# Deformable sampling with unpadded values, two groups to a product, and the offset loads on ScalarE's queue

### Which function is being tuned?

```python
def _dcnv3_core(xp, offset, mask):        # B, H, W, C, G, K = 4, 56, 56, 256, 16, 9
    ...
    for cx, cy in ((x0, y0), (x0 + 1, y0), (x0, y0 + 1), (x0 + 1, y0 + 1)):
        wgt = (1 - jnp.abs(pxf - cx)) * (1 - jnp.abs(pyf - cy))
        valid = ((cx >= 0) & (cx < W) & (cy >= 0) & (cy < H)).astype(x.dtype)
        ...
        v = jnp.take_along_axis(xg, idx, axis=1)
        acc = acc + (wgt * valid)[..., None] * v
    mf = flat(mask)[..., None]
    out = (acc * mf).reshape(B, H * W, K, G, GC).sum(axis=2)
    return out.reshape(B, H, W, C)
...
xp = x @ w_in + b_in
mask = softmax(x1 @ w_mask + b_mask)      # over the 9 taps
y = _dcnv3_core(xp, offset, mask) @ w_out + b_out
x = x + gamma1 * _ln(y, ln1_g, ln1_b)
```

### What was edited?

The values of a column are loaded without zeros (1 KB a row in place of sixteen pieces of 64 bytes). One product takes the values of two neighbouring groups (32 rows of sums) and the band of both (2 x 56 columns); of its result only the even group's rows with the even band and the odd group's rows with the odd band are wanted. Two constant columns of zeros and ones pick them: ScalarE scales the even half into the buffer, and VectorE adds the odd half in a new step. The buffer's order changes so that both read and write along it. Rows 62 and 63 of each half now take part as well. The offsets of a column are fetched by ScalarE's queue, between its exponential and its copy of the sums. The softmax buffer has eight slots in place of four, and VectorE's second step is moved ahead of its scaling.

```diff
-        v_sb = sb("v", [P, RING, GROUPS, 2 * GC])
+        v_sb = sb("v", [P, RING, C])
+        sides = sb("sides", [P, 2])
...
-        yT = sb("yT", [P, 2, KC, PIX])
+        yT = sb("yT", [P, 2, PIX, KC])
...
+        def half_of(q, t):
+
+            return y_ps[:, q % 2, :, t * KC * SIDE:(t + 1) * KC * SIDE]
+
+        def turned(q):
+
+            return yT[:, q % 2].rearrange("p (b y) c -> p b (y c)", b=2)
...
-                    sp.dma_start(v_sb[b * APART:(b + 1) * APART, slot, :, 0:GC],
-                                 bass.AP(xp.tensor, first, [[C, APART], [GC, GROUPS], [1, GC]])).then_inc(v_ready[slot], 16)
+                    sp.dma_start(v_sb[b * APART:(b + 1) * APART, slot], bass.AP(xp.tensor, first, [[C, APART], [1, C]]))\
+                        .then_inc(v_ready[slot], 16)
...
-                    ahead = near(n, j, 5)
-                    if ahead:
-                        load_om(*ahead)
...
-            pool.memset(v_sb[:], 0.0).then_inc(emptied, 1)
...
-                wait(v, approved, g - 3)
-                v.tensor_tensor(mask[:, q % 4].rearrange("p (k g) -> p k g", g=GROUPS),
+                wait(v, approved, g - COLS + 1)
+                v.tensor_tensor(mask[:, q].rearrange("p (k g) -> p k g", g=GROUPS),
...
+            def join(g, q):
+                v.wait_ge(y_halved, g + 1)
+                v.scalar_tensor_tensor(out=turned(q), in0=half_of(q, 1), scalar=sides[:, 1:2], in1=turned(q), op0=ALU.mult,
+                                       op1=ALU.add).then_inc(y_taken, 1)
...
                     do(peak, 3)
+                    do(centre, 3)
+                    do(join, -1)
                     do(scale, -4)
-                    do(centre, 3)
                     do(add_x, -4)
...
+            def load_om(g, q):
+
+                act.wait_ge(hatted, g - 3)
+                act.wait_ge(centred, g - 3)
+                act.dma_start(om_sb[:, q % 4], omv[g]).then_inc(om_ready[q % 4], 16)
...
-                act.activation(yT[:, q % 2].rearrange("p c (b y) -> p b c y", b=2),
-                               y_ps[:, q % 2, :, 0:KC * SIDE].rearrange("p b (c y) -> p b c y", c=KC), ACT.Copy).then_inc(y_taken, 1)
+                act.activation(turned(q), half_of(q, 0), ACT.Identity, scale=sides[:, 0:1]).then_inc(y_halved, 1)
...
-                    for step, d in ((weigh, 3), (exp, 3), (take, 0), (evict, 2)):
+                    for step, d in ((weigh, 3), (exp, 3), (load_om, 5), (take, 0), (evict, 2)):
...
-                for odd in range(2):
-                    for dx in range(SPAN):
-                        for b in range(2):
-                            for s in range(P // (2 * GC)):
-                                group = c * (GROUPS // KC) + 2 * s + odd
-                                at = (2 * group - odd) * GC
-                                rows = slice(b * APART, b * APART + WIDE)
-                                ins = pe.matmul(y_ps[2 * GC * s:2 * GC * (s + 1), q % 2, b, c * SIDE:(c + 1) * SIDE],
-                                                v_cols[rows, (q + dx) % RING, at:at + 2 * GC],
-                                                band[rows, q % 2, :, dx * GROUPS + group],
-                                                start=(c == 0 and odd == 0 and dx == 0), stop=(odd == 1 and dx == SPAN - 1),
-                                                skip_group_check=True)
+                for dx in range(SPAN):
+                    for b in range(2):
+                        rows = slice(b * APART, (b + 1) * APART)
+                        for s in range(P // (2 * GC)):
+                            group = c * (GROUPS // KC) + 2 * s
+                            at = dx * GROUPS + group
+                            to = y_ps[2 * GC * s:2 * GC * (s + 1), q % 2, b, 0:2 * KC * SIDE].rearrange("p (t y c) -> p c t y", t=2, c=KC)
+                            ins = pe.matmul(to[:, c],
+                                            v_sb[rows, (q + dx) % RING, group * GC:(group + 2) * GC],
+                                            band[rows, q % 2, :, at:at + 2].rearrange("p y g -> p g y"),
+                                            start=(c == 0 and dx == 0), stop=(dx == SPAN - 1), skip_group_check=True)
...
+    given["halves"] = np.tile(np.repeat(np.eye(2, dtype=np.float32), GC, axis=0), (P // (2 * GC), 1))
```

More of the change, by code:

```diff
@@ L546, in places, with dcn_sample @@
     return np.concatenate([own, np.broadcast_to(rest, (PIX, rest.size))], 1).astype(np.float32)
-def dcn_sample(nc, xp, om, reach, sheets, far_y, x, out, w_out, b_out, gain, bias, factor, ident, place, limit=float(REACH)):
+def dcn_sample(nc, xp, om, reach, sheets, far_y, x, out, w_out, b_out, gain, bias, factor, ident, place, halves, limit=float(REACH)):
     xv = x.rearrange("(h r g j) c -> h g r (j c)", h=2, r=PIX, g=CHUNKS)
@@ L590, in dcn_sample @@
         most_g = sb("most_g", [PIX, GROUPS])
-        mask = sb("mask", [PIX, 4, KG])
+        mask = sb("mask", [PIX, COLS, KG])
         total = sb("total", [PIX, GROUPS])
@@ L643, in dcn_sample @@
         approved = sem("approved")
+        y_halved = sem("y_halved")
         y_taken = sem("y_taken")
@@ L655, in dcn_sample @@
         g_dma = sem("g_dma")
-        WLOADS = 8
+        WLOADS = 9
         BANDS = len(list(pieces()))
@@ L775, in _ @@
                              (gain_bc[:], row_bc(gain, PIX)), (bias_bc[:], row_bc(bias, PIX)), (fac_bc[:], row_bc(factor, PIX)),
-                             (reach_sb[:], reach), (place_sb[:], place)):
+                             (reach_sb[:], reach), (place_sb[:], place), (sides[:], halves)):
                 sp.dma_start(dst, src).then_inc(w_ready, 16)
@@ L779, in _ @@
                 load_om(g, g)
-            sp.wait_ge(emptied, 2)
+            sp.wait_ge(emptied, 1)
             spread_out(0, 0)
@@ L873, in general @@
                 for c in range(4):
-                    then(pool.tensor_tensor(g_w[:, c], g_w[:, c], mask[:, q % 4], ALU.mult))
+                    then(pool.tensor_tensor(g_w[:, c], g_w[:, c], mask[:, q], ALU.mult))
                 then(pool.tensor_scalar(g_low[:, 0], g_low[:, 0], float(h * WIDE + 1), float(2 * WIDE), ALU.add, ALU.mult))
@@ L911, in general @@
                         for p0 in range(0, P, PIECE):
-                            pool.dma_start(yT[p0:p0 + PIECE, q % 2, c], bass.AP(far_y.tensor, c * P + p0, [[1, PIECE], [C, PIX]]))\
+                            pool.dma_start(yT[p0:p0 + PIECE, q % 2, :, c], bass.AP(far_y.tensor, c * P + p0, [[1, PIECE], [C, PIX]]))\
                                 .then_inc(g_dma, 16)
@@ L956, in sum_up @@
                 v.wait_ge(exped, g + 1)
-                v.tensor_reduce(total[:], mask[:, q % 4].rearrange("p (k g) -> p g k", g=GROUPS), AX.X, ALU.add).then_inc(summed, 1)
+                v.tensor_reduce(total[:], mask[:, q].rearrange("p (k g) -> p g k", g=GROUPS), AX.X, ALU.add).then_inc(summed, 1)
             def invert(g, q):
@@ L965, in divide @@
                 v.wait_ge(inverted, g + 1)
-                dst = mask[:, q % 4].rearrange("p (k g) -> p k g", g=GROUPS)
+                dst = mask[:, q].rearrange("p (k g) -> p k g", g=GROUPS)
                 v.tensor_tensor(dst, dst, spread(total[:], TAPS), ALU.mult).then_inc(masked, 1)
@@ L973, in weigh @@
                 wait(v, built, (g - 1) * TAPS)
-                v.tensor_tensor(hatm[:, q % 2], hat[:, q % 2, :, KG:2 * KG], spread(mask[:, q % 4], SH), ALU.mult)\
+                v.tensor_tensor(hatm[:, q % 2], hat[:, q % 2, :, KG:2 * KG], spread(mask[:, q], SH), ALU.mult)\
                     .then_inc(weighted, 1)
@@ L1064, in _ @@
             walk(body)(v)
+            join(NCOL - 1, COLS - 1)
             for g in range(NCOL - 4, NCOL):
@@ L1091, in exp @@
                 act.wait_ge(centred, g + 1)
-                act.activation(mask[:, q % 4], mask[:, q % 4], ACT.Exp).then_inc(exped, 1)
+                act.activation(mask[:, q], mask[:, q], ACT.Exp).then_inc(exped, 1)
+            def load_om(g, q):
+                act.wait_ge(hatted, g - 3)
+                act.wait_ge(centred, g - 3)
+                act.dma_start(om_sb[:, q % 4], omv[g]).then_inc(om_ready[q % 4], 16)
             def clear(g):
@@ L1143, in project @@
                 for c in range(KC):
-                    ins = pe.matmul(o_ps[0:PIX, q % 2, 0:C], yT[:, q % 2, c], wo_sb[:, c], start=(c == 0), stop=(c == KC - 1))
+                    ins = pe.matmul(o_ps[0:PIX, q % 2, 0:C], yT[:, q % 2, :, c], wo_sb[:, c], start=(c == 0), stop=(c == KC - 1))
                 ins.then_inc(o_made, 1)
-            v_cols = v_sb[:].rearrange("p s g e -> p s (g e)")
             def column(g, q, c):
-                for odd in range(2):
-                    for dx in range(SPAN):
-                        for b in range(2):
-                            for s in range(P // (2 * GC)):
-                                group = c * (GROUPS // KC) + 2 * s + odd
-                                at = (2 * group - odd) * GC
```

(10 more changed lines are left out.)

### What does the profiler show before the change?

One profiled execution on the slowest core, in us unless ns is written; L12 is line 12 of the kernel. 1 busy time (PEld: TensorE's weight loads), 2 busy tenths in 40 slices (PEclk: granted clock), 3 DMA queues, 4 the chain that ended last, 5 costly groups with the idle time before them and its releaser, 6 DMA issues. The chain is left out here.

```text
span 7952.2 us, 229960 instructions
## 1 busy us (share of the span) xinstructions
PE 5574.4 (70%) x91858; PEld 4449.7 (56%) x91858; DVE 4618.3 (58%) x9755; ACT 3087.9 (39%) x6093; POOL 2065.4 (26%) x1847
## 2 busy tenths in 40 slices
PE   5763444444445465777776998845888888886999
PEld 3442333333333343444445997633777777775999
DVE  5774555555555556555554665312666666665666
ACT  2332323223233211555553222201666666664222
POOL 2554545555545422100110111000111111111111
PEclk7875656666656588999998999877999999998999
DMA  3226767777667622000001111355000000001111
GB/s 98 85 71 93 108 108 108 112 109 108 106 104 111 107 76 79 25 22 22 24 24 36 42 42 40 53 104 109 14 15 15 15 15 16 15 15 27 43 42 38
DMA packets 654080, 476.48 MB, mean 60 GB/s; under 512 B 487044, under 2 KB 608553, under 8 KB 643003
## 3 DMA queue, kind: packets, MB, share of 16 engines
q1 hardware_dynamic: 653307, 466.06, 30.2%
HBM read 297.07 MB, written 181.69 MB: 60 GB/s over the span
## 5 line engine op out<-in xcount | busy, mean ns | idle before, releaser
L1158 PE MATMUL sa_y_ps<-sa_band,sa_v 62*32 62x56 f32 x50176 | 805.2, 280 | 1161.1 <-issue 782.2
L1158 PEld LDWEIGHTS sa_y_ps<-sa_band,sa_v 62*32 62x32 f32 x50176 | 689.2, 132 | 1309.1 <-issue 1307.3
L812 POOL TENSOR_TENSOR sa_part<-sa_hat,sa_hatm 112x400 f32<-112x400 f32 x1008 | 1053.3, 1082 | 1001.2 <-DVE sa_hatm L974 1001.2
L985 DVE TENSOR_TENSOR sa_wt_ps<-sa_wt_ps,sa_part 112x400 f32<-112x400 f32 x1008 | 580.9, 576 | 587.6 <-ACT sa_wt_ps L1097 567.8
L1112 ACT ACTIVATE sa_yT<-sa_y_ps 128x224 f32<-128x224 f32 x112 | 40.1, 358 | 1483.4 <-PE sa_y_ps L1158 1483.4
L1548 ACT ACTIVATE m_hT<-m_hp,m_b 128x448 f32<-128x448 f32 x504 | 320.4, 636 | 751.9 <-PE m_hp L102 542.2
L100 PE MATMUL m_yp<-m_w_high,m_h_high 128*112 128x256 f32 x1792 | 506.7, 283 | 0.0
L102 PE MATMUL m_yp<-m_w_high,m_h_low 128*112 128x256 f32 x1792 | 502.9, 281 | 0.0
L101 PE MATMUL m_yp<-m_w_low,m_h_high 128*112 128x256 f32 x1792 | 502.7, 281 | 0.0
L100 PE MATMUL sp_g_ps<-sp_x_high,sp_wq_high 128*128 128x260 f32 x1176 | 403.2, 343 | 122.6 <-ACT sp_kB L2936 107.2
L2779 POOL TENSOR_TENSOR sp_rstd<-sp_mv,sp_half 128x1 f32<-128x1 f32 x98 | 54.0, 551 | 1290.4 <-DVE sp_mv L2829 1290.4
(11 more groups left out here) (249 smaller groups left out, 14209.9 us busy)
## 6 DMA issues: line engine op xcount, KB each, us to landing
sa_band<-sheets SPq DMA_DIRECT2D x448, 154.0 KB
sheets<-sa_wt SPq DMA_DIRECT2D x224, 171.5 KB
sa_band<-sheets SPq DMA_DIRECT2D x224, 112.0 KB
m_xt<-one SPq DMA_DIRECT2D x56, 448.0 KB
two<-m_yo SPq DMA_DIRECT2D x56, 448.0 KB
sa_band<-sheets SPq DMA_DIRECT2D x224, 98.0 KB
om<-fr_oms SPq DMA_DIRECT2D x14, 1512.0 KB, 6.9
sa_om<-om SPq DMA_DIRECT2D x112, 189.0 KB, 6.9
```

The source lines that it names most:

```text
L812: pool.tensor_tensor(part[:, two, k].rearrange("p s (t g) -> p s t g", g=GROUPS), gx.to_broadcast(shape), gy.to_broadcast(shape), ALU.mult ...
L985: v.tensor_tensor(patch(k), patch(k), part[:, q % 2, k], ALU.add).then_inc(tapped, 1)
L1158: ins = pe.matmul(y_ps[2 * GC * s:2 * GC * (s + 1), q % 2, b, c * SIDE:(c + 1) * SIDE], v_cols[rows, (q + dx) % RING, at:at + 2 * GC], ban ...
```

### How long did it take before?

| what | value |
| --- | --- |
| time, median of 3 runs | 7958.25 us (7948.61 to 7962.72) |
| the profiled execution | 7953.78 us |
| its span in the trace | 7952.2 us |
| TensorE (PE) busy, products | 5574.4 us, 70% |
| VectorE (DVE) busy | 4618.3 us, 58% |
| ScalarE (ACT) busy | 3087.9 us, 39% |
| GpSimd (POOL) busy | 2065.4 us, 26% |

### What did the forecast say?

With TensorE off the path, the VectorE and ScalarE ring was to bound sampling: 12.4 us plus 0.6 allowance is 13.0 a column, 5.77 less, times 112 columns 646 us, so 7312 us, range 7235 to 7440.

### Did it help?

New time over old: 0.9434, so faster.

| kernel | time, median | ratio to the kernel before (95% interval) |
| --- | --- | --- |
| before | 7956.89 us | |
| after | 7505.0 us (7502.31 to 7511.31) | 0.9434 (0.9418 to 0.945) |

The gain is 452 us; 646 were forecast, and the time lies above the range. Outside the sampling nothing moved: 7952.2 us of span less 2102 us of sampling before is 5850 us, 7506.0 less 1650.5 us after is 5855 us.

The account below looks back on a forecast made before the run.

Parts of the forecast that it names:

- TensorE sets the pace, 18.77 us a column: Sampling stage before the change: TensorE's 448 small products a column and its own issue pauses fix the time, 18.77 us.
- 112 wide products in 3.4 us, with the projection 6 to 8 us: TensorE in sampling: 112 double-width products a column take about 3.4 us, some 6 to 8 us with a pause and output projection.
- What is left is the ring of VectorE and ScalarE, 12.4 us: Sampling with TensorE off the path: exponential to ninth tap 6.89 us, eviction to exponential 5.28 us, 12.4 us with handovers.
- the bare ring: Sampling columns at the VectorE and ScalarE loop's 12.4 us alone, without the allowance: kernel at 7245 us.
- 0.6 us for contention and the loop's edges: Allowance per sampling column, added to the 12.4 us of the VectorE and ScalarE loop.
- the 13.0 us forecast: Predicted time of one sampling column after the change, allowance included, 5.77 us less than before.
- The slower way, wide products that no longer overlap: TensorE in sampling: gapped writes make 112 products take 0.28 us each, 31.4 us a column, kernel about 9370 us; slower 0.03.

### Why the direction was right and the size was not

The main cause of the gain is the products. Halving their number (224 in the trace for a column in place of 448) and doubling their width took TensorE off the path: the pauses for its own issue ahead of these products, outside the sampling's first and last stretch, fell from 673 to 10.8 us. With all of the change but the whole-row loads the kernel took 7585 us against 7965 before, 380 of the 452 us (it leaves the odd groups out of the sums). Whole-row loads alone, under the old products, gave 78 us (there the sums are of other channels). The softmax buffer's eight slots and VectorE's new order were not tried apart from the products; that the products carry these 380 us rests on the pauses that went. Fetching the offsets by ScalarE gave nothing that can be measured: with that part undone the kernel took 7493 us, against 7505 with it.

What kept the gain from 646 us are the stores of finished rows. A store of 53 rows runs on one DMA engine; its 4 KB rows follow each other at 0.154 us, 16 us for the 106 rows of two images and 19 us in the store looked at, where other transfers came between, and the share of the next band and of the next values that this engine has to bring stands behind them. So two columns of eight took 20.3 and 21.9 us where most of the others took 12.34. With the same stores issued as 48 and 5 rows, the changed kernel took 7236 us and its long columns were gone; with 47 and 6 rows, the same number of issues, it took 7456 us. The Trainium skill says in DMA: Bandwidth & Descriptors, section Why a DMA increments its semaphore by 16 and not by 1, that a transfer uses the largest number of engines up to 16 that divides its slowest dimension, which makes 1 for 53 and for 47 and 16 for 48. By that rule, the trace agrees: 1.04 engines busy during the store of 53 rows, and the stall gone with 48 and 5 but not with 47 and 6.

Point by point:

- "TensorE sets the pace, 18.77 us a column": wrong for the columns with a store, right for the others as far as the runs go. 18.77 us is a mean over unlike columns; TensorE also waited 378.5 us for transfers before the change. The kernel before took 7791 us with its stores spread, 17.40 us a column. The wait had a line of its own in the source view of the products that the prediction used, and the prediction passed over it:

```profile
  DMA sa_v<-xp: 378.5, 59
```

- "112 wide products in 3.4 us, with the projection 6 to 8 us": the count was taken from the code, while the 448 before are records of the trace, which has two for each of these products: 224 a column are left, half and not a quarter. They took 2.96 + 2.91 us, and from 1277.98 to 1285.67 us with the projection, 7.7 us. The upper bound held, and as TensorE was off the path, the time did not hang on the rest.
- "What is left is the ring of VectorE and ScalarE, 12.4 us": right, 12.34 us in most columns. The kernel without the stall took 7236 us, where the bare ring was priced at 7245; that the two lie so close is in part luck, as its sampling took 12.55 us a column, 17 us more in all, and what lies outside the sampling 21 us less than before. VectorE's new addition (0.44 us) and the offset fetch did not lengthen it.
- "0.6 us for contention and the loop's edges": this is the term that failed. Over the stage it was 14.74 - 12.34 = 2.4 us a column. The two long columns make (20.33 - 12.34) + (21.94 - 12.34) = 17.6 us in eight columns, 2.2 us a column; the loop's edge, 2.3 us in eight, makes 0.3. What is left above the 13.0 us forecast, 1.74 us in each of 112 columns, is 195 us, and the time lies 193 us above 7312. The step behind it, that with TensorE gone only the ring is left, took every column for the one in the 30 us of timeline that it read and did not ask what SyncE's queue does in the columns with a store.
- The slower way, wide products that no longer overlap: did not occur. 112 records stand within 2.96 us, at a median of 0.365 us each. Its price of 9370 us was too low besides, as it counted 112 records a column and not 224.

Not settled by a run: what makes TensorE's pauses in issue before the change. They did not move with the number of small transfers. The trace points to the loading of TensorE's own instructions. The queue of the kind "instruction" with 16 KB transfers, before (800 to 2600 us) and after (800 to 2200 us; transfers, MB, share of 16 engines):

```profile
q8 instruction: 354, 5.80, 1.7%
```

```profile
q8 instruction: 185, 3.03, 1.1%
```

That is 3.7 a column before and 1.9 after, and before the change one lands for every 128 products at the median. Of TensorE's 346 idle stretches over 0.3 us there (neither product nor weight load), 290 end 1.2 to 2.0 us after such a landing (638 of 944 us), where chance would give about one in six: those from 1508.76 and 1513.19 land at 1510.33 and 1515.10, and the products go on at 1512.06 and 1516.36. By this reading fewer products help because they are fewer instructions to load; no run changed the loading by itself, so it stays a reading. The loop's edge was not tried either.

### What carries over to other kernels?

A mean time per turn hides turns of different kinds: before pricing what is left when the busiest engine goes, list the turns of one whole loop one by one, and price the odd ones (here two of eight, with a store) by themselves. A wait that is small beside the main one (378 of 2102 us here) is the first candidate for the next bound. A store or load whose row count has no useful factor can hold up one engine's share of all later transfers of its queue; splitting 53 rows into 48 and 5 was worth 269 us here, more than half of what the change itself brought.

### What did the runs show of the hardware?

- A store of 53 rows of 4 KB kept one of 16 DMA engines busy (13 packets in 2 us, 1.04 engines) and blocked only that engine's share of later transfers of the queue: band loads then took up to 13.3 us from issue to landing, 7.2 us once the rows were spread.
- Such a store also takes the issuing engine longer: its four issues took SyncE 6.63 us and six issues with 47 and 6 rows 5.88 us, but six with 48 and 5 rows 2.61 us.
- Small pieces are felt by the next issue: the offset fetch took SyncE 3.6 us at the median behind values in 64-byte pieces, and 0.37 us in the same kernel with whole rows, while the values themselves took much the same to issue (two issues 1.30 us in pieces and 1.16 us in whole rows, in the columns looked at).
- With 448 small products a column, TensorE paused for about 2 us at every 128 of them, and most pauses ended 1.2 to 2.0 us after a 16 KB transfer of instructions had landed (290 of 346 between 800 and 2600 us).
